# Blank rows in eight pieces, router weights behind x, scales in four groups, frames cleared late: the preparation stage of a two-layer kernel

## The chip, the cores and the metric

The kernel runs on one core of one Trainium2 chip. The metric is the device time of one execution in microseconds (us). Every engine (PE = TensorE, DVE = VectorE, ACT = ScalarE, POOL = GpSimd, SP = SyncE) runs its own stream of instructions and waits on semaphores for the others; SP does little but issue DMAs.

## The reference

The input x has 8 batches of 512 tokens of 128 features. Layer 0 is softmax attention with 16 heads plus a mixture of 8 experts, layer 1 is attention over the heads of a token plus an MLP with blockwise FP4 rounding. The stage that is changed computes only the beginning of layer 0:

```python
xn = _layernorm(x, axis=-1)                       # per token, 128 features
q = (xn @ Wq.T + bq); k = (xn @ Wk.T + bk); v = (xn @ Wv.T + bv)
xf = xn * rsqrt(mean(xn * xn) + eps) * ln_w       # input of the experts
logits = xf @ Wg + bg                             # 8 experts, top 2 of them
vals, idx = jax.lax.top_k(logits, 2); topk_w = softmax(vals)
x = x + attention(q, k, v) @ Wo.T + bo + sum over the 2 chosen experts
```

## The kernel before

Four stages follow each other, each in a block of its own that ends when all engines are through: preparation, attention of layer 0, experts, layer 1. `prep` is the preparation. x lies in `x_tok`, 32 tiles (NT) of 128 tokens, 4 tiles (TT) to a batch.

Its head: SP loads x (L238, 8 DMAs). ACT issues the 14 loads of weights and constants (L260, semaphore `weights_loaded`). DVE takes the moments of a batch's tiles (L343) and turns them into variances (`row_variance`, eight small operations L74 to L81). POOL computes the scales (`scales`, L307 to L312): 1/sqrt of the variance by a power operation (L307), three small operations, and a second power (L312). `norm` on DVE is three operations on 128x512 (L354, L362, L368) that give xn and xf of one batch. The first group of scales is for batch 0, the second for batches 1 and 2, the third for the five that are left.

Then the pipeline over eight batches, `pipelined(engine, 8, unroll, head, tail, step)`: the first and last steps are written out, the middle ones are a hardware loop. In step c PE transposes xn and xf (L481), makes q, k (L487), v (L491) and the router's logits (L498); ACT copies the transposed tiles to SBUF (L273, L277), then takes q and k out and splits each into three bf16 parts together with POOL and DVE (ACT L284, L287, L290; POOL L330, L333 for q; DVE L401, L408 for k); POOL keeps xf's rows (L324); DVE norms batch c+1, adds v's bias (L395) and stores the logits (L404). SP writes the parts to DRAM (L246, four DMAs of 192 KB a batch) and, after step 1, loads batch 0's query and key frames back (`load_qk`, L174 and L179, 18 DMAs). From batch 2 on ACT's L284 waits until the parts of batch c-2 are written, since it reuses their buffer.

Constants: PE and ACT begin step 0, and DVE begins its step 0, only when all 14 loads have landed. The frames are the attention's operands: QZ (queries, two buffers of 128x8192 bf16; zeroed by POOL L316 and by ACT L264) and KS (keys, set to one by POOL L315; only its last rows keep that value). `xs` is the DRAM table of rows for the experts; one DMA of 6 MB fills it with blank rows (L251), after SP's x loads.

Its tail: after the last batch DVE chooses the experts and counts places (L419 to L468), PE counts (L504, L505), ACT computes one exponential (L293), zeroes the value frame VA (L264) and sets its ones (L296).

Of the kernel before, what the change touches and what calls it, by code (L numbers as in the profile page):

```python
# [10 lines left out]
P = 128  # L11
# [41 lines left out]
def span(c, width):  # L53

    return bass.ds(c * width, width)
# [14 lines left out]
def build(nc, a, out):  # L70
# [33 lines left out]
    with ctx:  # L104
# [77 lines left out]
        def prep(v_all, xf_tok, lg, QZ, KS, VA, s_qk):  # L182
# [4 lines left out]
            with stage() as (st, sem):  # L187
                def t(name, shape, dt=FP32):
# [22 lines left out]
                cmp = t("cmp", [P, NS, E])  # L211
                of_slot = t("of_slot", [P, NS])
                loads = [(ident, a["ident"]), (wq, a["WqT"]), (wk, a["WkT"]), (wv, a["WvT"]), (wg, a["Wg"]), (lnw, a["lnw"]),
                         (bqk, a["bqk0"]), (bv, a["bv"].to_broadcast([P, F])), (bg, a["bg"].to_broadcast([P, E])),
                         (tok2, a["tok2"]), (iota, a["iota"].to_broadcast([P, E])), (tri, a["tri"]), (every, a["every"]),
                         (slot0, a["slot0"].to_broadcast([P, NS]))]

                s_w, s_x, s_hn, s_one = sem("weights_loaded"), [sem("first_x_loaded"), sem("x_loaded")], sem("half_neg_set"), sem("ones_set")
                s_frame, s_vframe = sem("frames_set"), sem("value_frame_zero")
# [14 lines left out]
                with nc.Block() as block:  # L234
                    @block.sync
                    def _(sp):
                        for c in range(B):
                            sp.dma_start(x_tok[:, c * TT:(c + 1) * TT, :],  # L238
                                         a["x"][c].rearrange("(i p) f -> p i f", p=P)).then_inc(s_x[min(c, 1)], 16)

                        def step(c, p, turn, edge):
                            for n, (scr, s_3) in enumerate(((qscr, s_q3), (kscr, s_k3))):
                                sp.wait_ge(s_3, c + 1)
                                dst = scr[bass.ds(c, 1)].rearrange("b h (s d) x t -> h (b d x) s t", d=D)
                                for hp in range(2):
                                    sp.dma_start(dst[hp], part[hp * 64:hp * 64 + 64, p, n, :, :]).then_inc(s_scr[p], 16)  # L246
                            if edge == 1:
                                sp.wait_ge(s_scr[0], WRITES)
                                sp.wait_ge(s_frame, 3)
                                load_qk(sp, QZ, KS, s_qk, 0, 0, (0, 1))  # L250
                        sp.dma_start(xs, a["blank"]).then_inc(s_cleared, 16)  # L251
                        pipelined(sp, B, 2, 2, 0, step)
                        for p in range(2):
                            sp.wait_ge(s_scr[p], WRITES * B // 2)
                        sp.wait_ge(s_cleared, 16)

                    @block.scalar
                    def _(act):
# [3 lines left out]

                        def zero(dst, done):
                            nc.scalar.mul(dst, unit_col[:, :].to_broadcast([P, dst.shape[1]]), 0.0).then_inc(done, 1)  # L264
                        zero(QZ[:, 1].rearrange("p a s t -> p (a s t)"), s_frame)
                        act.wait_ge(s_w, 16 * len(loads))

                        def step(c, p, turn, edge):
# [19 lines left out]
                            for n, (s_r, s_2) in enumerate(((s_qr, s_q2), (s_kr, s_k2))):  # L288
# [6 lines left out]
                        act.wait_ge(s_vframe, 1)  # L295
                        nc.scalar.mul(VA[:, :, :, 17:18].rearrange("p a b c -> p a (b c)"),  # L296
                                      unit_col[:, :].unsqueeze(2).to_broadcast([P, 2, TT * H]), 1.0).then_inc(s_frame, 1)

                    @block.gpsimd
                    def _(pool):  # L300
                        nc.gpsimd.memset(unit_col[:, :], 1.0).then_inc(s_one, 1)
                        nc.gpsimd.memset(half_neg, -0.5).then_inc(s_hn, 1)
                        link = Chain(pool, s_ps)

                        def scales(n, at):
                            pool.wait_ge(s_var, min(n, 2))
# [12 lines left out]
                        def step(c, p, turn, edge):  # L319
                            if edge == 1:  # L320
                                scales(3, slice(3 * TT, NT))
                            pool.wait_ge(s_rms, 3 if edge is None or edge >= 3 else (edge + 3) // 2)
# [12 lines left out]
                        pipelined(pool, B, 2, 2, 2, step)  # L335
                        pool.wait_ge(s_rows, B)

                    @block.vector
                    def _(dve):
                        link = Chain(dve, s_sm)  # L340

                        def moments(tile):
                            nc.vector.bn_stats(stats[:, bass.ds(tile, 1), :].rearrange("p a b -> p (a b)"),  # L343
                                               x_tok[:, bass.ds(tile, 1), :].rearrange("p a b -> p (a b)")).then_inc(s_st, 1)
# [34 lines left out]
                        dve.wait_ge(s_x[1], 16 * (B - 1))  # L379
                        with dve.Fori(1, B) as c:  # L380
                            for i in range(TT):
                                moments(c * TT + i)
                        dve.wait_ge(s_st, NT)
                        variance(slice(TT, NT), s_var)
                        dve.wait_ge(s_w, 16 * len(loads))
                        dve.wait_ge(s_rms, 2)

                        def step(c, p, turn, edge):
                            if edge == 2 - 1:
                                norm(c + 1, 1 - p, late=True)  # L390
                                dve.wait_ge(s_rms, 3)
                            elif edge is None or edge < B - 1:
# [6 lines left out]
                            if edge is None or edge >= 1:  # L399
# [10 lines left out]
                        pipelined(dve, B, 2, 2, 2, step)  # L410

                        step_ = Chain(dve, s_gate)
                        all_logits = [P, NT, E]
# [10 lines left out]
                            step_(nc.vector.tensor_tensor(onehot[:, :, :], ga[:, :, :], over(idx), ALU.is_equal))  # L424

                        dve.wait_ge(s_lgs, B)
                        first_of_largest(lg, ew[:, 0, :], ew[:, 1, :], oh1)
                        step_(nc.vector.scalar_tensor_tensor(gb[:, :, :], oh1[:, :, :], -3e38, lg[:, :, :], ALU.mult, ALU.add))
                        first_of_largest(gb, ew[:, 2, :], ew[:, 4, :], oh2)
# [41 lines left out]
                    def _(pe):  # L471
# [28 lines left out]
                            last.then_inc(s_lg, 1)  # L500
                        pipelined(pe, B, 2, 2, 2, step)
                        pe.wait_ge(s_chosen, 1)
                        chosen = ga[:, :, :].rearrange("p i e -> p (i e)")
                        nc.tensor.matmul(ps[:, 6, 0:NT * E], tri[:, :], chosen, start=True, stop=True)  # L504
                        nc.tensor.matmul(ps[:, 6, NT * E:2 * NT * E], every[:, :], chosen, start=True, stop=True).then_inc(s_count, 1)  # L505
# [1252 lines left out]
```

## Time and profile before

| | us |
|---|---|
| median of 3 runs | 1186.05 (1183.31 to 1186.92) |
| profiled execution, its own time | 1183.37 |
| span of that profile | 1181.6 |
| busy PE / DVE / ACT / POOL | 962.7 / 860.0 / 707.1 / 660.8 |
| preparation: start to SP's first issue of the attention stage | 117.62 |

All times in rows are microseconds from the span's start (a mean is in ns). A timeline row reads: start, duration, engine and line, operation, output<-input, shape, count, and in brackets how long the engine had been idle and what ended that. ACTq and SPq rows are DMA issues. A wait row reads: engine, what was waited for, total us, times, longest.

### The profile page before, as it was taken

How to read it: one execution, taken by the hardware profiler on the slowest of the kernel's cores; microseconds unless marked ns; L12 is line 12 of the kernel's file. 1: busy time of each engine (PE TensorE's matmuls, PEld its weight loads, DVE VectorE, ACT ScalarE, POOL GpSimd, SP SyncE). 2: the span in 40 equal slices, each digit the busy share in tenths (PEclk: the TensorE clock that was granted, in tenths of full speed). 3: DMA queues.
4: the chain of work that ended last, by engine and by line, in shares of the span. 5: the costliest groups of instructions: out<-in, count | busy, mean ns of one | idle time of the engine just before them, and what ended most of it. 6: DMA issues, size and time to landing. Idle time of an engine off the chain costs nothing. (4 is left out here: it accounts for less than half of the span.)

```text
span 1181.6 us, 17326 instructions
## 1 busy us (share of the span) xinstructions
PE 962.7 (81%) x4773; PEld 540.6 (46%) x4773; DVE 860.0 (73%) x1402; ACT 707.1 (60%) x1277; POOL 660.8 (56%) x616
## 2 busy tenths in 40 slices
PE   0663899899988999889778899989518999999995
PEld 0442122223232322223256677767305676667774
DVE  5467777777777777777267777777328999999993
ACT  2454166666666666666666767767315776676652
POOL 7642133333334331111247777777556999999995
PEclk9876599999999999999979999999759999999996
DMA  9253030302122120300054444343151110110000
GB/s 298 61 127 80 24 69 20 71 22 63 33 50 41 44 55 14 53 2 2 2 152 123 131 135 130 108 129 95 36 69 18 24 27 6 27 19 9 5 10 14
DMA packets 78177, 70.84 MB, mean 60 GB/s; under 512 B 14329, under 2 KB 68860, under 8 KB 77244
## 3 DMA queue, kind: packets, MB, share of 16 engines
q1 hardware_dynamic: 62652, 54.97, 18.1%
q0 software_dynamic: 13440, 14.56, 5.6%
q10 hardware_dynamic: 2016, 0.50, 0.2%
q8 instruction: 30, 0.49, 0.2%
q14 instruction: 39, 0.32, 0.1%
HBM read 50.86 MB, written 24.96 MB: 64 GB/s over the span
## 5 line engine op out<-in xcount | busy, mean ns | idle before, releaser
L739 DVE TENSOR_REDUCE mx_a<-ps 128x1 f32<-128x512 f32 x512 | 323.6, 682 | 111.2 <-PE ps L816 111.1
L681 ACT ACTIVATE PR_a<-ps 128x512 f32<-128x512 f32 x512 | 269.8, 602 | 94.6 <-PE ps L836 86.8
L836 PE MATMUL ps<-QZ,KS 99*128 99x512 bf16 x512 | 195.8, 388 | 39.2 <-ACT PR_a L681 38.6
L816 PE MATMUL ps<-KS,QZ 96*128 96x512 bf16 x512 | 204.4, 402 | 17.0 <-DMA bo_a<-in_bo 12.5
L156 POOL TENSOR_TENSOR mrow_a<-nm_a,unit_col 16x128 bf16<-16x128 f32 x32 | 12.4, 388 | 286.7 <-ACT nm_a L687 286.7
L1326 POOL TENSOR_TENSOR pv<-ex,qkv 128x2048 f32<-128x2048 f32 x32 | 150.7, 4710 | 11.6 <-ACT ex L1565 11.6
L848 PE MATMUL ps<-PR_a,VA 128*32 128x512 f32 x1024 | 139.2, 616 | 0.7 <-ACT PR_a L681 0.7
L816 PEld LDWEIGHTS ps<-KS,QZ 96*128 96x128 bf16 x512 | 50.5, 99 | 180.0 <-DVE mx_a L739 105.7
L979 POOL TENSOR_TENSOR w_lo_e<-raw_e,w_hi_e 128x512 fp32r<-128x512 f32 x69 | 89.2, 1307 | 65.1 <-ACT w_hi_e L1007 64.8
L1647 PE MATMUL ps<-prod,ident 128*128 128x256 f32 x512 | 114.2, 381 | 8.2 <-issue 7.6
L985 POOL DMA_INDIRECT ytok<-yt_e,dest_e x92 | 94.3, 1025 | 31.4 <-issue 24.0
L1647 PEld LDWEIGHTS ps<-prod,ident 128*128 128x128 f32 x512 | 96.0, 190 | 24.2 <-issue 11.6
L836 PEld LDWEIGHTS ps<-QZ,KS 99*128 99x128 bf16 x512 | 50.1, 99 | 102.9 <-ACT PR_a L681 64.5
L1123 PE MATMUL ps<-x_hi_e,w_hi_e 128*128 128x512 f32 x184 | 80.0, 435 | 19.3 <-DVE h_e L1073 19.3
L1445 DVE TENSOR_REDUCE o<-pv 128x128 f32<-128x2048 f32 x32 | 72.3, 2258 | 12.7 <-POOL pv L1326 12.7
L1073 DVE SCALAR_TENSOR_TENSOR h_e<-ps,bias_e,act_a_e 128x512 f32<-128x512 f32 x92 | 68.5, 745 | 15.4 <-ACT act_a_e L1025 13.6
L1046 ACT CAST h_hi_e<-h_e 128x512 fp32r<-128x512 f32 x92 | 57.0, 620 | 36.6 <-DVE h_e L1073 36.6
L1110 DVE TENSOR_TENSOR h_lo_e<-h_e,h_hi_e 128x512 fp32r<-128x512 f32 x92 | 73.7, 802 | 0.1
L1125 PE MATMUL ps<-x_hi_e,w_lo_e 128*128 128x512 f32 x184 | 73.4, 399 | 0.0
L1124 PE MATMUL ps<-x_lo_e,w_hi_e 128*128 128x512 f32 x184 | 73.1, 397 | 0.0
L651 POOL DMA_INDIRECT xs<-xf_tok,place x64 | 62.7, 979 | 16.4 <-issue 16.4
L161 DVE TENSOR_TENSOR prod<-ps,qkv 128x1792 f32<-128x1792 f32 x32 | 63.1, 2012 | 5.3 <-ACT qkv L1544 5.3
(236 smaller groups left out, 1783.8 us busy)
## 6 DMA issues: line engine op xcount, KB each, us to landing
QZ<-qscr SPq DMA_DIRECT2D x96, 64.0 KB
xs<-in_blank SPq DMA_DIRECT2D x1, 6072.0 KB, 23.0
xt_e<-xs SPq DMA_DIRECT2D x23, 264.0 KB, 3.9
raw_e<-in_W1a SPq DMA_DIRECT2D x23, 256.0 KB, 2.8
raw_e<-in_W1b SPq DMA_DIRECT2D x23, 256.0 KB, 3.3
raw_e<-in_W SPq DMA_DIRECT2D x23, 256.0 KB, 3.6
x_tok<-ytok POOLq DMA_DIRECT2D x16, 256.0 KB, 4.8
qscr<-part_p SPq DMA_DIRECT2D x16, 192.0 KB, 2.8
```

Source lines behind the costliest of these rows:

```text
L681: nc.scalar.activation(PR[:, u % 2, j, :], ps[:, pos % 3, :], ACT.Exp, scale=scale).then_inc(s_pr, 1)
L739: nc.vector.reduce_max(mx[:, g % 2, col:col + 1], ps[:, max_bank(g, u, i), :], AX.X).then_inc(s_mxr, 1)
L816: nc.tensor.matmul(ps[:, max_bank(g, u, i), :], q[:, qt * P:(qt + 1) * P], kk, start=True, stop=True).then_inc(s_mxp, 1)
L836: nc.tensor.matmul(ps[:, pos % 3, :], k[:, kt * P:(kt + 1) * P], q, start=True, stop=True).then_inc(s_sc, 1)
L848: last = nc.tensor.matmul(ps[32 * j:32 * j + 32, AVB, :], VA[:, p, kt * H + 4 * j + g, at:at + 32], PR[:, u % 2, j, :], start=(g % 2 == 0 ...
L979: nc.gpsimd.tensor_tensor(w_lo[s % NB][:, n, :], raw[s % 2][:, n, :], w_hi[s % NB][:, n, :].bitcast(FP32), ALU.subtract).then_inc(s_wlo, 1)
L985: nc.gpsimd.indirect_dma_start(out=ytok[:, :], out_offset=bass.IndirectOffsetOnAxis(ap=dest[:, s % 4, i:i + 1], axis=0), in_=yt[:, s % 2, ...
L1110: nc.vector.tensor_tensor(h_lo[:, ft, :], h32[:, ft % 2, :], h_hi[:, ft, :].bitcast(FP32), ALU.subtract).then_inc(s_lo, 1)
L1123: nc.tensor.matmul(out, hi, m_hi, start=start, stop=False)
L1125: return nc.tensor.matmul(out, lo, m_hi, start=False, stop=stop)
L1326: nc.gpsimd.tensor_tensor(pv[:, k, :].rearrange("p (h d g) -> p h d g", d=D, g=H), ex[:, j % 2, k, :].rearrange("p (h g) -> p h g", g=H).u ...
L1647: last = nc.tensor.matmul(ps[:, SC, k * HH:(k + 1) * HH], ident[:, :], prod[:, j % 2, k, d * HH:(d + 1) * HH], start=d == 0, stop=d == D - 1)
```

## The change

SP no longer issues the one DMA of blank rows behind x. It issues five constant loads that only the router needs there (they leave ACT's list, and have a semaphore of their own that DVE and PE await before the router), and an eighth of the blank rows behind each batch's part writes. The scales come in four groups (batch 0; 1, 2; 3, 4; 5 to 7), the variances in three (batch 0; 1, 2; 3 to 7); x has three semaphores to match. The moments' loop on DVE is unrolled. POOL's memset of KS shrinks to the 3 rows that keep it and moves behind the last batch; its memset of QZ's first half stands behind the second group of scales; ACT's zeroing of QZ's second half moves to the stage's end. Core of the diff (the first line on `zero(QZ[:, 1]` is ACT's, ahead of step 0, the second is the last of its stage):

```diff
-                         (tok2, a["tok2"]), (iota, a["iota"].to_broadcast([P, E])), (tri, a["tri"]), (every, a["every"]),
-                         (slot0, a["slot0"].to_broadcast([P, NS]))]
+                router_loads = [(tok2, a["tok2"]), (iota, a["iota"].to_broadcast([P, E])), (tri, a["tri"]), (every, a["every"]),
+                                (slot0, a["slot0"].to_broadcast([P, NS]))]
...
                                 load_qk(sp, QZ, KS, s_qk, 0, 0, (0, 1))
-                        sp.dma_start(xs, a["blank"]).then_inc(s_cleared, 16)
+                            part_rows = span(c, NS * CH // B)
+                            sp.dma_start(xs[part_rows, :], a["blank"][part_rows, :]).then_inc(s_cleared, 16)
+                        for dst, src in router_loads:
+                            sp.dma_start(dst[:, :], src).then_inc(s_wr, 16)
                         pipelined(sp, B, 2, 2, 0, step)
...
-                        zero(QZ[:, 1].rearrange("p a s t -> p (a s t)"), s_frame)
                         act.wait_ge(s_w, 16 * len(loads))
...
+                        zero(QZ[:, 1].rearrange("p a s t -> p (a s t)"), s_frame)
...
                         scales(1, slice(0, TT))
-                        nc.gpsimd.memset(KS[:, :, :, :], 1.0).then_inc(s_frame, 1)
-                        nc.gpsimd.memset(QZ[:, 0, :, :, :], 0.0).then_inc(s_frame, 1)
                         scales(2, slice(TT, 3 * TT))
+                        nc.gpsimd.memset(QZ[:, 0, :, :, :], 0.0).then_inc(s_zero, 1)
...
                             if edge == 1:
-                                scales(3, slice(3 * TT, NT))
+                                scales(3, slice(3 * TT, 5 * TT))
+                            if edge == 3:
+                                scales(4, slice(5 * TT, NT))
...
+                        pool.wait_ge(s_q3, B)
+                        nc.gpsimd.memset(KS[2 * KROWS:2 * KROWS + MROWS, :, :, :], 1.0).then_inc(s_frame, 1)
...
-                        with dve.Fori(1, B) as c:
-                            for i in range(TT):
-                                moments(c * TT + i)
+                        for r in range(TT, 3 * TT):
+                            moments(r)
+                        dve.wait_ge(s_st, 3 * TT)
+                        variance(slice(TT, 3 * TT), s_var)
+                        dve.wait_ge(s_x[2], 16 * (B - 3))
+                        for r in range(3 * TT, NT):
+                            moments(r)
                         dve.wait_ge(s_st, NT)
-                        variance(slice(TT, NT), s_var)
+                        variance(slice(3 * TT, NT), s_var)
```

On POOL, at the head of the stage, before the change (small_p holds means, variances and scales; var_ready is DVE's variance):

```order
L312 TENSOR_TENSOR small_p<-small_p 128x4 [waits pool_step]
L315 MEMSET KS 128x8192
L316 MEMSET QZ 128x8192
L307 TENSOR_TENSOR small_p<-small_p 128x8 [waits var_ready]
L309 TENSOR_TENSOR small_p<-small_p 128x8 [waits rstd_ready]
```

And with the change, on POOL at the same place:

```order
L316 TENSOR_TENSOR small_p<-small_p 128x8 [waits pool_step]
L320 MEMSET QZ 128x8192
L329 TENSOR_TENSOR xf_tok<-xnS_p,small_p 128x4x128 [waits xn_ready,rms_ready]
L335 TENSOR_TENSOR qkr_p<-qk_p,part_p 128x512 [waits q_part1]
L338 TENSOR_TENSOR part_p<-qkr_p,part_p 128x512 [waits q_part2]
L311 TENSOR_TENSOR small_p<-small_p 128x8 [waits var_ready]
```

The KS memset is gone from here, and the QZ memset stands between the second group of scales and POOL's part of step 0; the third group (8 columns of 20) is behind step 0.

On SP, from the x loads to the end of batch 0's writes, before the change (xs is the table of rows, qscr and kscr the parts in DRAM):

```order
L238 DMA x_tok<-in_x 128x4x128 x8
L251 DMA xs<-in_blank 96x16192
L246 DMA qscr<-part_p 64x3x512 [waits q_part3]
L246 DMA qscr<-part_p 64x3x512
L246 DMA kscr<-part_p 64x3x512 [waits k_part3]
L246 DMA kscr<-part_p 64x3x512
```

And with the change, on SP, from the end of step 1's frame loads to batch 2's writes:

```order
L179 DMA KS<-kscr 8x4096
L253 DMA xs<-in_blank 16x12144
L45 UNCONDITIONAL_BRANCH
L45 ISA
L247 ISA [waits q_part3]
L247 DMA qscr<-part_p 64x3x512
L247 ISA
L247 DMA qscr<-part_p 64x3x512
L247 DMA kscr<-part_p 64x3x512 [waits k_part3]
L247 DMA kscr<-part_p 64x3x512
```

The blank rows move from ahead of all part writes to behind each batch's; in step 1 the piece stands behind the 18 frame loads and ahead of batch 2's writes.

On ACT, at the end of the stage, before the change (VA is the value frame, router_gap DVE's difference of the two logits):

```order
L290 CAST part_p<-qkr_p 128x512 [waits k_rest]
L293 ACTIVATE ew_p<-ew_p 128x32 [waits router_gap]
L264 ACTIVATE VA<-unit_col 128x5248
L296 ACTIVATE VA<-unit_col 128x128 [waits value_frame_zero]
L234 UNCONDITIONAL_BRANCH
```

And with the change, on ACT at the same place:

```order
L293 CAST part_p<-qkr_p 128x512 [waits k_rest]
L296 ACTIVATE ew_p<-ew_p 128x32 [waits router_gap]
L268 ACTIVATE VA<-unit_col 128x5248
L299 ACTIVATE VA<-unit_col 128x128 [waits value_frame_zero]
L268 ACTIVATE QZ<-unit_col 128x8192
L235 UNCONDITIONAL_BRANCH
```

The zeroing of QZ is now the last thing that ACT does before the stage's closing barrier.

## Rows read from the trace of the kernel before

**Rows 1.** Who waited for whom, 0 to 125 us: total us, times, longest.
```profile
PE ps L481 <- DMA slot_p<-in_slot: 31.2, 1, 31.2
ACT qk_p L284 <- DMA kscr<-part_p: 8.0, 1, 8.0
DVE v_all L395 <- POOL small_p L312: 6.0, 1, 6.0
```
**Rows 2.** DMA issues, 0 to 130 us: count, KB each, median us from issue to landing.
```profile
xs<-in_blank SPq DMA_DIRECT2D x1, 6072.0 KB, 23.0
...
bg_p<-in_bg ACTq DMA_DIRECT2D x1, 4.0 KB, 5.8
```
**Rows 3.** DMA traffic of 14 to 28 us, nearly all of it the blank rows.
```profile
DMA packets 154, 5.00 MB, mean 357 GB/s; under 512 B 73, under 2 KB 77, under 8 KB 77
```
**Rows 4.** Timeline of the head, 0 to 31 us: start, us, engine and line.
```profile
4.32 0.87 DVE L343 BATCH_NORM_STATS2 stats_p<-x_tok 128x6 f32<-128x128 f32 x4 [4.32 <-DMA x_tok<-in_x]
4.58 0.46 ACTq L260 DMA_DIRECT2D bg_p<-in_bg  x1
...
10.45 7.03 ACT L264 ACTIVATE QZ<-unit_col 128x8192 bf16<-128x8192 f32 x1
...
11.05 0.69 DVE L368 TENSOR_TENSOR xfS_p<-xnS_p,small_p 128x512 f32<-128x512 f32 x1 [1.61 <-POOL small_p L312]
...
17.76 6.92 POOL L316 MEMSET QZ<- 128x8192 bf16 x1
...
21.71 3.00 DVE L75 TENSOR_SCALAR small_p<-small_p 128x28 f32<-128x28 f32 x1
...
26.15 1.64 POOL L307 TENSOR_TENSOR small_p<-small_p 128x8 f32<-128x8 f32 x1 [1.47 <-DVE small_p L81]
...
...
30.41 1.04 POOL L324 TENSOR_TENSOR xf_tok<-xnS_p,small_p 128x512 f32<-128x512 f32 x1
```
**Rows 5.** Timeline of steps 0 to 3, 36 to 62 us.
```profile
38.44 1.15 POOL L333 TENSOR_TENSOR part_p<-qkr_p,part_p 128x512 bf16<-128x512 f32 x1 [0.73 <-ACT part_p L290]
...
39.56 3.98 POOL L307 TENSOR_TENSOR small_p<-small_p 128x20 f32<-128x20 f32 x1
...
40.06 0.71 DVE L354 TENSOR_TENSOR xc_p<-x_tok,small_p 128x512 f32<-128x512 f32 x1
...
51.79 0.58 ACT L273 COPY xnT_p<-ps 128x512 f32<-128x512 f32 x1
...
55.99 1.48 POOL L330 TENSOR_TENSOR qkr_p<-qk_p,part_p 128x512 f32<-128x512 f32 x1 [1.96 <-ACT part_p L287]
...
59.20 0.58 ACT L273 COPY xnT_p<-ps 128x512 f32<-128x512 f32 x1
...
60.13 1.52 DVE L354 TENSOR_TENSOR xc_p<-x_tok,small_p 128x512 f32 x1
```
**Rows 6.** Timeline: SP's frame loads and batch 2's writes, ACT's step 4.
```profile
55.30 8.75 SPq L174 DMA_DIRECT2D QZ<-qscr  x12
...
68.83 1.30 SPq L246 DMA_DIRECT2D kscr<-part_p  x2
...
75.77 0.69 ACT L284 ACTIVATE qk_p<-ps,bqk_p 128x512 f32<-128x512 f32 x1 [7.99 <-DMA kscr<-part_p]
...
82.42 0.69 ACT L284 ACTIVATE qk_p<-ps,bqk_p 128x512 f32<-128x512 f32 x1 [1.62 <-issue]
```
**Rows 7.** Timeline of the tail, 98 to 118 us.
```profile
98.79 1.51 POOL L333 TENSOR_TENSOR part_p<-qkr_p,part_p 128x512 bf16<-128x512 f32 x1 [1.02 <-ACT part_p L290]
...
106.28 0.18 DVE L433 TENSOR_SCALAR ew_p<-ew_p 128x32 f32<-128x32 f32 x1
...
110.74 0.43 ACT L296 ACTIVATE VA<-unit_col 128x128 f32<-128x128 f32 x1
...
116.36 0.18 DVE L468 TENSOR_SCALAR slot_key<-of_slot_p 128x23 f32<-128x23 f32 x1
117.62 0.38 SPq L590 DMA_DIRECT2D wo_a<-in_WoT  x1
```

More of the change, by code:

```diff
@@ L213, in prep @@
                 loads = [(ident, a["ident"]), (wq, a["WqT"]), (wk, a["WkT"]), (wv, a["WvT"]), (wg, a["Wg"]), (lnw, a["lnw"]),
-                         (bqk, a["bqk0"]), (bv, a["bv"].to_broadcast([P, F])), (bg, a["bg"].to_broadcast([P, E])),
-                         (tok2, a["tok2"]), (iota, a["iota"].to_broadcast([P, E])), (tri, a["tri"]), (every, a["every"]),
-                         (slot0, a["slot0"].to_broadcast([P, NS]))]
-                s_w, s_x, s_hn, s_one = sem("weights_loaded"), [sem("first_x_loaded"), sem("x_loaded")], sem("half_neg_set"), sem("ones_set")
-                s_frame, s_vframe = sem("frames_set"), sem("value_frame_zero")
+                         (bqk, a["bqk0"]), (bv, a["bv"].to_broadcast([P, F])), (bg, a["bg"].to_broadcast([P, E]))]
+                router_loads = [(tok2, a["tok2"]), (iota, a["iota"].to_broadcast([P, E])), (tri, a["tri"]), (every, a["every"]),
+                                (slot0, a["slot0"].to_broadcast([P, NS]))]
+                s_w, s_wr, s_hn, s_one = sem("weights_loaded"), sem("router_weights_loaded"), sem("half_neg_set"), sem("ones_set")
+                s_x = [sem(f"x_loaded{n}") for n in range(3)]
+                s_zero, s_frame, s_vframe = sem("query_frame_zero"), sem("frames_set"), sem("value_frame_zero")
                 s_st, s_sm, s_var, s_ps = sem("stats_ready"), sem("small_step"), sem("var_ready"), sem("pool_step")
@@ L238, in _ @@
                             sp.dma_start(x_tok[:, c * TT:(c + 1) * TT, :],
-                                         a["x"][c].rearrange("(i p) f -> p i f", p=P)).then_inc(s_x[min(c, 1)], 16)
+                                         a["x"][c].rearrange("(i p) f -> p i f", p=P)).then_inc(s_x[min((c + 1) // 2, 2)], 16)
                         def step(c, p, turn, edge):
@@ L254, in _ @@
                             sp.wait_ge(s_scr[p], WRITES * B // 2)
-                        sp.wait_ge(s_cleared, 16)
+                        sp.wait_ge(s_cleared, 16 * B)
                     @block.scalar
@@ L305, in scales @@
                         def scales(n, at):
-                            pool.wait_ge(s_var, min(n, 2))
+                            pool.wait_ge(s_var, min(n, 3))
                             nc.gpsimd.tensor_tensor(rstd[:, at], var_eps[:, at], half_neg[:, at], ALU.pow).then_inc(s_rstd, 1)
@@ L314, in _ @@
                         scales(1, slice(0, TT))
-                        nc.gpsimd.memset(KS[:, :, :, :], 1.0).then_inc(s_frame, 1)
-                        nc.gpsimd.memset(QZ[:, 0, :, :, :], 0.0).then_inc(s_frame, 1)
                         scales(2, slice(TT, 3 * TT))
+                        nc.gpsimd.memset(QZ[:, 0, :, :, :], 0.0).then_inc(s_zero, 1)
                         def step(c, p, turn, edge):
                             if edge == 1:
-                                scales(3, slice(3 * TT, NT))
-                            pool.wait_ge(s_rms, 3 if edge is None or edge >= 3 else (edge + 3) // 2)
+                                scales(3, slice(3 * TT, 5 * TT))
+                            if edge == 3:
+                                scales(4, slice(5 * TT, NT))
+                            pool.wait_ge(s_rms, 4 if edge is None or edge >= 5 else (edge + 3) // 2)
                             pool.wait_ge(s_xn, c + 1)
@@ L334, in step @@
                                                     ALU.subtract).then_inc(s_q3, 1)
-                        pipelined(pool, B, 2, 2, 2, step)
+                        pipelined(pool, B, 2, 4, 2, step)
+                        pool.wait_ge(s_q3, B)
+                        nc.gpsimd.memset(KS[2 * KROWS:2 * KROWS + MROWS, :, :, :], 1.0).then_inc(s_frame, 1)
                         pool.wait_ge(s_rows, B)
@@ L342, in moments @@
                         def moments(tile):
-                            nc.vector.bn_stats(stats[:, bass.ds(tile, 1), :].rearrange("p a b -> p (a b)"),
-                                               x_tok[:, bass.ds(tile, 1), :].rearrange("p a b -> p (a b)")).then_inc(s_st, 1)
+                            nc.vector.bn_stats(stats[:, tile, :], x_tok[:, tile, :]).then_inc(s_st, 1)
                         def variance(at, done):
@@ L378, in _ @@
                         norm(0, 0, first=True)
[L379 to L382 removed]
+                        dve.wait_ge(s_x[1], 16 * 2)
+                        for r in range(TT, 3 * TT):
[5 more added lines that the diff above has]
+                            moments(r)
                         dve.wait_ge(s_st, NT)
[L384 removed]
+                        variance(slice(3 * TT, NT), s_var)
                         dve.wait_ge(s_w, 16 * len(loads))
@@ L388, in step @@
                         def step(c, p, turn, edge):
-                            if edge == 2 - 1:
-                                norm(c + 1, 1 - p, late=True)
+                            if edge == 2:
                                 dve.wait_ge(s_rms, 3)
-                            elif edge is None or edge < B - 1:
+                            if edge is None:
+                                dve.wait_ge(s_rms, 4)
+                            if edge is None or edge < B - 1:
                                 norm(c + 1, 1 - p, late=edge is None or edge >= 1)
@@ L409, in step @@
                                                     ALU.subtract).then_inc(s_k3, 1)
-                        pipelined(dve, B, 2, 2, 2, step)
+                        pipelined(dve, B, 2, 4, 2, step)
                         step_ = Chain(dve, s_gate)
@@ L426, in _ @@
                         dve.wait_ge(s_lgs, B)
+                        dve.wait_ge(s_wr, 16 * len(router_loads))
                         first_of_largest(lg, ew[:, 0, :], ew[:, 1, :], oh1)
@@ L502, in _ @@
                         pe.wait_ge(s_chosen, 1)
+                        pe.wait_ge(s_wr, 16 * len(router_loads))
                         chosen = ga[:, :, :].rearrange("p i e -> p (i e)")
```

2 lines of the change are left out of this document (1 added, 1 removed).

## The prediction, made before the changed kernel ran

> **What bounds the kernel now.** I read the page's slices first. The change touches only the preparation, which ends when SP issues the attention's first load at 117.62 [rows 7]; the 1060 us behind it keep their instructions. So the question is when that issue comes. The waits of the first 125 us say what holds the stage [rows 1]: PE does nothing for 31.2 us, until the last constant load has landed; DVE waits 6.0 us in step 1 for POOL's scales; ACT waits 8.0 us for a batch's parts to reach DRAM. The DMA table says why the first is so long: the blank rows take 23.0 us, while the ninth load of ACT's list (`bg`, issued at 4.58) needs 5.8 [rows 2, 4]. The loads behind it in the list queue beside 6 MB. The timeline then gives the order inside the head and the steps.
>
> **Part 1, the constants.** Nine loads remain ahead of step 0; the last lands at 4.58 + 5.8 = 10.4 [rows 2, 4]. PE and ACT then do their part of batch 0 between about 11 and 18, beside DVE's moments. This takes the 31.2 us wait off PE, but DVE and POOL decide what it is worth. The five router loads need only be there 80 us later: nothing.
>
> **Part 2, DVE and POOL at the head.** DVE ends batch 0's norm at 11.74, as before [rows 4]. Eight moments at 0.22 us (four took 0.87) end at 13.5. A variance takes some 0.3 for its first two operations and 1.44 for the rest with the hand-over to POOL (24.71, L75's end, to 26.15), so POOL begins the second scales at 15.25; these last 4.26 (26.15 to 30.41), so they end at 19.5, and the QZ memset of 6.92 follows, to 26.45. DVE meanwhile takes 20 moments (4.4 us) and reaches L75 of the last variance at 19.8. Here is the catch: before, L75 took 3.00 us and ended at 24.71, when POOL's memset ended (17.76 + 6.92 = 24.68) [rows 4]. Its own work on 28 elements can't be that; a 128x23 TENSOR_SCALAR takes 0.18 [rows 7]. So a TENSOR_SCALAR does not run beside a POOL memset; in the new order it stands 0.3 us behind the memset's start and waits all of it, to 26.45. Even if it got in first, L80 and L81 would be caught.
>
> From 26.45: the rest of the variance, 1.44. POOL now runs its step 0 at the same time, L324 (1.04) and L330 (about that of L333, 1.15) [rows 4, 5], both reading two operands, against DVE's small two-operand ones. That such pairs wait for each other shows at 60.13: L354 takes 1.52 beside POOL's L324, against 0.71 when POOL runs a power [rows 5]. I add 1.7 for two such waits: variance done at 29.5. Norm of batch 1: 1.5 beside L333, then two of 0.69 [rows 4] and gaps, to 32.5. Bias of v and k's rest, 0.69 each with gaps, to 34.0; ACT's cast of k's rest about 0.6, like its copy's 0.58 [rows 5]; ACT copies xn of batch 1 at **34.6**.
>
> **Part 3, scales in four groups.** In step 1 the third group has 8 columns, so 4.26 us and not twice the 3.98 of a 20-column power and more [rows 5]. It runs from 30.6 to 34.9 (L333 ahead of it ends at 29.4 + 1.15), before anyone needs it. DVE's 6.0 us wait goes. The fourth group (12 columns, between, about 5.5) is on POOL in step 3 and is needed at step 4, which the DMA wait of part 4 holds longer. Step 1 then costs what an unstalled slow-clock step cost, 59.20 − 51.79 = 7.4 [rows 5]: ACT copies batch 2's xn at 34.6 + 7.4 = 42.0, where it was 51.79. **Gain 9.8.** Bounds: 6.5 (rival A) and 12.5 (rival B).
>
> **Part 4, blank rows in pieces.** A piece is 759 KB. The rate of the blank rows alone is 357 GB/s [rows 3], so 0.777 MB takes 2.2 us of all 16 DMA engines, plus 0.6 of SP's time. Behind most batches this is free: a batch's own writes keep the DMA engines some 3 us of a step of 7. But in step 1 the piece stands behind the 18 frame loads, issued from 55.30, and ahead of batch 2's writes, whose last pair was issued at 68.83 and on which ACT's step 4 waited until 75.77 [rows 6]. That queue was full to the end of the wait, so 2.2 us more in it delay ACT's L284 by 2.2. **Loss 2.2**; bounds 0 (the DMA engines take the writes first) and 5 (piece and issue in full, and part of the next piece). Steps 5 to 7: batch 3's writes land at most two pieces later than before, some 4.4, and L284 of step 5 stood 6.65 behind that of step 4 [rows 6]: nothing.
>
> **Part 5, the tail.** ACT ended at 110.74 + 0.43 = 111.17; DVE at 116.54, and the next stage's issue came 1.08 after that [rows 7]. With the zeroing of QZ, 7.03 [rows 4], ACT ends at 118.2 in the old count: 1.7 after DVE. **Loss 1.7.** It is new on the path. The KS memset begins after POOL's last L333 (100.30 in the old count). No row has a memset of 3 partitions; between next to nothing and the 6.92 of 128x8192 I take 6.92, as it has the same elements to a partition. It ends at 107.2, and holds DVE's L433 (106.28) for 0.9 [rows 7]. ACT's 1.7 hides that.
>
> **Sum.** −9.8 + 2.2 + 1.7 = **−5.9 us**. The profiled execution's own time was 1183.37 (span 1181.6, 1.8 around it), so 1177.5 in its terms. It lay 2.7 under the median 1186.05; the same step under the median gives 1180.1. I predict **1180**.
>
> **Rivals.**
> A. *The port lock is worse than counted.* In scales 3, both powers (1.64 each) run beside DVE's norm of batch 1. If DVE waited for each, batch 1 comes 3.3 later, the gain is 2.6: 1183.4 in the median's terms, no change. Against it: L354 took 0.71 beside POOL's 3.98 us power, and ended while the power still ran. The Trainium skill (SBUF — State Buffer, section "SBUF: two separate sides") states that a VectorE operation with two SBUF inputs and a GpSimd operation that reads SBUF exclude each other for the whole instruction. The trace agrees for L354 against L324 (1.52), and not for the powers. By the rule the sum would be −2.6, by the rows −5.9. Chance 0.16.
>
> B. *DVE is not caught by the memset* (POOL starts it later, or L75 to L81 pass). DVE is ready 7 us earlier, but POOL's order stands: memset to 26.45, step 0 to 30.6, scales to 34.9, L324 of batch 1 to 36.1. Only then L330, which in the forecast comes 4.2 (51.79 to 55.99) [rows 5] behind the copy at 34.6, at 38.8. So 2.7 more: −8.6, 1177.4. Against: L75's 3.00 us. Chance 0.12.
>
> C. *Slower.* Place: SP's queue, from step 1 on. A piece reads and writes DRAM, and the part writes go there too; if beside them a piece costs double, 4.4 us, plus the 3 of the writes, a step needs 7.4 of DMA time, and every step from 4 to 7 (6.65 to 7.4 apart) is held by ACT's wait for writes two batches back. At 5.8 a piece it is 8.8 against 7.0: step 4 loses 5.8, the four steps 1.8 each, 7.2; −9.8 + 5.8 + 7.2 + 1.7 = +4.9, 1191. It decides from about 4.5 a piece. Against: 357 GB/s was reached with nothing else to do, but also with 65 KB packets like these. Chance 0.09.
>
> D. *A small version of C*: only step 4 loses more, 5 to 6 us for two pieces and issue: −2.5, 1183.5, no change. Chance 0.10.
>
> E. *The change doesn't do what it says*, a constant still lands late: no gain at the head, 1.7 + 2.2 lost, less the 4.3 of smaller scales: 1185.7. `bg` landed within 5.8 before, so 0.03.
>
> Forecast 0.50. Its own range is 1177 to 1182.5. The measurement can tell about 0.3%, 3.6 us, from no change. Faster: forecast and B, less the forecast's slow edge, 0.61. Same: A, D, E and that edge, 0.30. Slower: C, 0.09. Range 1175 to 1186: B and the spread of single runs (1183.31 to 1186.92) below, A, D and E above; C is left out.
>
> **What would show it.** PE's first transpose near 11 us, not 31; the second variance's L75 ending with the QZ memset near 26.5; ACT's copy for batch 2 near 42; v's bias in step 1 without a wait for scales; ACT's DMA wait in step 4 still there and longer than 8.0; the attention's first issue near 111.7, with ACT's QZ row ending about 1.1 before it. Wrong if the copy comes before 39 or after 45, if later steps wait for part writes, or if the stages behind the preparation change.

## The result and the profile after

| | before | changed |
|---|---|---|
| median of 6 runs, us | 1184.68 | 1173.81 |
| profiled execution, own time / span | 1183.37 / 1181.6 | 1174.48 / 1172.7 |
| SP's first issue of the attention stage | 117.62 | 108.35 |
| PE's first product of the attention | 120.96 | 111.72 |

The ratio is 0.9911 (95% interval 0.9891 to 0.9932): faster by 8 to 13 us. I had forecast 5.9 less, 1180 with a range of 1175 to 1186. The direction held, the size was too small. 9.2 us of the gain lie in the preparation; from PE's first product to the end the traces have 1060.6 us before and 1061.0 after. In the other kernels below, whose later stages are the same, that stretch was 1057.5 to 1065.5, so a whole time read from one run carries some 4 us that no edit explains. I therefore compare positions in the preparation and give the ratios of the whole times, with their 95% intervals, as a check; a gain of 1 or 2 us in the preparation doesn't show in them.

The waits of the changed kernel, 0 to 118 us, against [rows 1]:

```profile
POOL qkr_p L335 <- ACT part_p L290: 14.1, 5, 8.5
...
PE ps L493 <- DMA bg_p<-in_bg: 10.8, 1, 10.8
...
ACT qk_p L287 <- DMA kscr<-part_p: 8.1, 1, 8.1
```

PE's wait of 31.2 us has become one of 10.8, for the ninth constant. DVE's wait for scales is gone. ACT's wait for part writes has stayed. DVE in the head, a timeline (start, us, engine and line), against [rows 4]:

```profile
19.13 0.18 DVE L75 TENSOR_SCALAR small_p<-small_p 128x20 f32<-128x20 f32 x1
19.34 0.19 DVE L76 TENSOR_TENSOR small_p<-stats_p 128x20 f32<-128x20 f32 x1
...
20.22 6.05 DVE L80 TENSOR_SCALAR small_p<-small_p 128x20 f32<-128x20 f32 x1
26.31 0.97 DVE L81 TENSOR_SCALAR small_p<-small_p 128x20 f32<-128x20 f32 x1
27.19 0.68 DVE L360 TENSOR_TENSOR xc_p<-x_tok,small_p 128x512 f32<-128x512 f32 x1
27.90 1.52 DVE L368 TENSOR_TENSOR xnS_p<-xc_p,small_p 128x512 f32<-128x512 f32 x1
```

POOL beside it, and again in step 3:

```profile
19.32 6.93 POOL L320 MEMSET QZ<- 128x8192 bf16 x1
26.20 1.04 POOL L329 TENSOR_TENSOR xf_tok<-xnS_p,small_p 128x512 f32<-128x512 f32 x1
...
46.59 2.72 POOL L311 TENSOR_TENSOR small_p<-small_p 128x12 f32<-128x12 f32 x1
...
51.10 2.30 POOL L316 TENSOR_TENSOR small_p<-small_p 128x12 f32<-128x12 f32 x1
53.37 1.04 POOL L329 TENSOR_TENSOR xf_tok<-xnS_p,small_p 128x512 f32<-128x512 f32 x1
```

The memset shut DVE out until 26.2, as forecast, but at L80 and not at L75. Six of the variance's eight operations (L74 to L79) were done by then. Only L81 (0.97 us) and one of norm's three (L368, 1.52 us) then met POOL. ACT's steps, against [rows 5, 6]:

```profile
32.28 0.58 ACT L276 COPY xnT_p<-ps 128x512 f32<-128x512 f32 x1
...
40.24 0.58 ACT L276 COPY xnT_p<-ps 128x512 f32<-128x512 f32 x1
...
47.74 0.58 ACT L276 COPY xnT_p<-ps 128x512 f32<-128x512 f32 x1
...
56.63 0.58 ACT L276 COPY xnT_p<-ps 128x512 f32<-128x512 f32 x1
...
65.92 0.69 ACT L287 ACTIVATE qk_p<-ps,bqk_p 128x512 f32<-128x512 f32 x1 [8.12 <-DMA kscr<-part_p]
```

Batch 2's copy is 11.55 earlier (51.79 to 40.24), step 4's L287 9.85 earlier (75.77 to 65.92). Step 3 took 8.9 us where it had taken 7.4, with the fourth scales in it. The tail, against [rows 7]:

```profile
89.67 6.92 POOL L342 MEMSET KS<- 3x8192 bf16 x1
...
95.59 1.04 DVE L445 TENSOR_SCALAR ew_p<-ew_p 128x32 f32<-128x32 f32 x1
...
100.29 7.02 ACT L268 ACTIVATE QZ<-unit_col 128x8192 bf16<-128x8192 f32 x1
...
106.02 0.18 DVE L480 TENSOR_SCALAR slot_key<-of_slot_p 128x23 f32<-128x23 f32 x1
108.35 0.38 SPq L603 DMA_DIRECT2D wo_a<-in_WoT  x1
```

The memset of three rows took as long as that of 128 (6.92 us). It holds the router's first TENSOR_SCALAR, L445, to its end (1.04 us for 0.18). ACT ends at 107.31, 1.1 behind DVE.

### The profile page after: what moved, and what is told of

Read it like the earlier page. It is cut to its first block and busy times, and to the rows that moved or that the text cites. A ratio compares the mean times of both kernels' runs of the same rounds, so it can differ in the third digit from the quotient of the medians.

```text
span 1172.7 us, 17258 instructions
## 1 busy us (share of the span) xinstructions
PE 966.4 (82%) x4773; PEld 542.7 (46%) x4773; DVE 866.5 (74%) x1410; ACT 707.7 (60%) x1277; POOL 664.7 (57%) x621
## 5 line engine op out<-in xcount | busy, mean ns | idle before, releaser
L156 POOL TENSOR_TENSOR mrow_a<-nm_a,unit_col 16x128 bf16<-16x128 f32 x32 | 12.5, 390 | 287.0 <-ACT nm_a L700 287.0
```

## The experiments

Step c begins with ACT's copy of xn of batch c. Below, "copy 1" and "copy 2" are ACT's copies of xn of batches 1 and 2, "L287" the first such row of step 4 whatever its line, "issue" SP's first of the attention and "product" PE's first there. Changed kernel: copy 1 at 32.28, copy 2 at 40.24, L287 at 65.92, issue 108.35, product 111.72.

### The constants alone, in the kernel before

```diff
-                         (tok2, a["tok2"]), (iota, a["iota"].to_broadcast([P, E])), (tri, a["tri"]), (every, a["every"]),
-                         (slot0, a["slot0"].to_broadcast([P, NS]))]
+                         ]
...
+                        for dst, src in router_loads:
+                            sp.dma_start(dst[:, :], src).then_inc(s_wr, 16)
                         sp.dma_start(xs, a["blank"]).then_inc(s_cleared, 16)
```

> The kernel before, with the change's first part alone: nine constant loads ahead of step 0, the five router loads on SP behind x and ahead of the blank rows (one DMA as before). 'End' is SP's first issue of the attention stage, 117.62 us before and 108.35 with the whole change; ACT copies batch 1 at 39.14 and 32.28, batch 2 at 51.79 and 40.24. Theory 1 (POOL's and DVE's order in the head takes back most of what the constants free): PE begins near 11, but L75 ends with POOL's second memset as before, POOL's scales for batch 1 end near 30.4; ACT copies batch 1 near 35 and batch 2 near 46.7, since the 20-column scales stay; the end is near 112.6, about half of the 9.3 us. Theory 2 (the constants are the whole gain): batch 2 near 41, the end below 109.5.

Measured: copy 2 at 47.37, L287 71.19, issue 114.39, product 118.06; ratio to before 0.9968 (0.9949 to 0.9987). Of the 9.3 us at the issue the constants give 3.2, and 4.4 of the 11.55 at copy 2. Theory 1 holds against theory 2, though the end is 1.8 later than it said (a third of the gain and not half): steps 5 and 6 ran 8.6 and 7.1 us. Removing a 20 us wait from PE gives 3 where POOL and DVE were nearly as late.

### Three groups of scales

```diff
-                                scales(3, slice(3 * TT, 5 * TT))
-                            if edge == 3:
-                                scales(4, slice(5 * TT, NT))
+                                scales(3, slice(3 * TT, NT))
```

> The changed kernel, but with three groups of scales again, the third of 20 columns ahead of POOL's step 1. Theory 1 (the split is worth what POOL's longer pass costs step 1, less what the fourth group costs step 3, since step 3's loss is hidden by ACT's wait for part writes anyway): ACT copies batch 2 near 44.8 (40.24), step 3 takes 7.4 and not 8.9, ACT's L287 of step 4 is near 70.4 (65.92), the end near 112.8. Theory 2 (the split only moves POOL's work from step 1 to step 3): the end within 1 us of 108.35.

Measured: copy 2 at 43.05, L287 68.76 (both 2.8 later), issue 110.71, product 114.08; 0.9949 (0.9919 to 0.998). The third group's first and last rows, of 8 columns in the changed kernel and of 20 here (with DVE's norm of batch 2 between them):

```profile
31.13 2.08 POOL L311 TENSOR_TENSOR small_p<-small_p 128x8 f32<-128x8 f32 x1
...
35.34 1.67 POOL L316 TENSOR_TENSOR small_p<-small_p 128x8 f32<-128x8 f32 x1
```

```profile
31.26 3.98 POOL L311 TENSOR_TENSOR small_p<-small_p 128x20 f32<-128x20 f32 x1
...
33.14 0.69 DVE L358 TENSOR_TENSOR xc_p<-x_tok,small_p 128x512 f32<-128x512 f32 x1
...
33.86 0.69 DVE L366 TENSOR_TENSOR xnS_p<-xc_p,small_p 128x512 f32<-128x512 f32 x1
...
34.59 0.69 DVE L372 TENSOR_TENSOR xfS_p<-xnS_p,small_p 128x512 f32<-128x512 f32 x1
...
36.29 3.57 POOL L316 TENSOR_TENSOR small_p<-small_p 128x20 f32<-128x20 f32 x1
```

The split is worth 2.4 us at the issue and not the 4.4 that I expected: the group takes 8.6 us here, and with 8 columns, beside DVE, it takes 5.9 and not 4.3. Step 3, which has no scales here, took 5.7 us and not 8.9, but L287 is still as late as copy 2: ACT's wait for part writes hides what the fourth group costs. Both theories missed in size; the split does not merely move work.

### The forecast's case made true

```diff
+                        for r in range(NT - 4, NT):
+                            nc.vector.bn_stats(spare[:, r - NT + 4, :], x_tok[:, r, :]).then_inc(s_st, 1)
...
```

> The changed kernel, with four moments computed a second time (into a spare tile) ahead of DVE's last variance, so that its L75 comes after POOL's QZ memset has begun and not 0.2 us before, the case that the prediction took. With the change ACT copies batch 1 at 32.28, SP's first issue of the attention is at 108.35, PE's first product there at 111.72. Theory 1 (which operation of the variance is shut out decides how many small ones then meet POOL's step 0): L75 ends with the memset near 26.2, L76 and L77 take about 1 us each beside POOL, the variance ends near 29, ACT copies batch 1 at 34.0 to 34.6, PE's first product near 113.5. Theory 2 (the work costs only itself, 0.8 us, or nothing, since DVE waits for the memset anyway): the copy at 32.3 to 33.1.

DVE of this kernel, timeline:

```profile
19.95 6.37 DVE L75 TENSOR_SCALAR small_p<-small_p 128x20 f32<-128x20 f32 x1
26.35 0.99 DVE L76 TENSOR_TENSOR small_p<-stats_p 128x20 f32<-128x20 f32 x1
27.37 1.06 DVE L77 TENSOR_TENSOR small_p<-small_p 128x20 f32<-128x20 f32 x1
28.46 0.19 DVE L78 TENSOR_TENSOR small_p<-stats_p 128x20 f32<-128x20 f32 x1
...
29.22 1.63 DVE L361 TENSOR_TENSOR xc_p<-x_tok,small_p 128x512 f32<-128x512 f32 x1
```

This is the prediction's head, row for row: L75 caught, two waits of about 1 us, the variance done at 29.3 (29.5 in the prediction), norm's first operation stretched, copy 1 at 34.06 (34.6), copy 2 at 42.71 (42.0). The issue is at 110.24, the product at 113.60, both 1.9 later than with the change. The added moments themselves take 0.8 us, and DVE waits for the memset's end anyway. Theory 1 holds. By positions this kernel's gain over the one before is 7.4 us at the issue. Its ratio is 0.9954 (0.9937 to 0.9972), 5.4 us; that this is close to the forecast's 5.9 is no confirmation, since by ratios this kernel and the changed one lie 5.1 us apart, of which the positions have only 1.9.

### No TENSOR_SCALAR in the variance

```diff
-        link(nc.vector.tensor_scalar(mean, tmp_a, 0.5, None, ALU.mult))
+        link(nc.vector.scalar_tensor_tensor(mean, tmp_a, 0.5, unit_col[:, :].to_broadcast([P, mean.shape[1]]), ALU.mult, ALU.mult))
...
-        link(nc.vector.tensor_scalar(var, var, 1.0 / F, None, ALU.mult))
-        nc.vector.tensor_scalar(var_eps, var, 1e-5, None, ALU.add).then_inc(done, 1)
+        one = unit_col[:, :].to_broadcast([P, var.shape[1]])
+        link(nc.vector.scalar_tensor_tensor(var, var, 1.0 / F, one, ALU.mult, ALU.mult))
+        nc.vector.scalar_tensor_tensor(var_eps, var, 1e-5, one, ALU.add, ALU.mult).then_inc(done, 1)
```

> The changed kernel, but the three TENSOR_SCALAR operations of each variance are SCALAR_TENSOR_TENSOR with a column of ones as second operand. With the change, L80 of the last variance took 6.05 us beside POOL's QZ memset (19.32 to 26.25). Theory 1 (only a one-input DVE operation is shut out by a memset; two-input ones are shut out by POOL operations that read): no DVE operation of the last variance takes over 0.3 us, DVE's norm of batch 1 ends near 23 and not 30.2; POOL's own order then bounds: ACT copies batch 1 near 30.1 (32.3 with the change), the end is 1.5 to 2.5 us earlier, 106 to 107. Theory 2 (a POOL memset holds any DVE operation that comes late in it): some operation still ends at 26.2 and the end stays at 108.4.

POOL and DVE of this kernel:

```profile
19.12 6.93 POOL L321 MEMSET QZ<- 128x8192 bf16 x1
...
20.04 0.18 DVE L81 SCALAR_TENSOR_TENSOR small_p<-small_p,unit_col 128x20 f32<-128x20 f32 x1
20.25 0.18 DVE L82 SCALAR_TENSOR_TENSOR small_p<-small_p,unit_col 128x20 f32<-128x20 f32 x1
20.37 0.69 DVE L361 TENSOR_TENSOR xc_p<-x_tok,small_p 128x512 f32<-128x512 f32 x1
```

The same values, in the same 0.18 us each, straight through the memset: which operation it is decides. TENSOR_TENSOR rows (L361 here) run through it too. Copy 1 comes at 29.24, copy 2 at 38.77, issue 106.77, product 110.13 (1.6 earlier); ratio 0.9917 (0.9884 to 0.9951), which is too wide to show the 1.6. Theory 1 holds, and with it the arithmetic of the prediction's rival B: with DVE free, POOL's order gives 3.0 at copy 1 and only 1.5 at copy 2, where the gain over the kernel before is 13.0 (12.5 in B).

### QZ's first half zeroed by ACT, none of it by POOL

POOL's memset goes, and ACT gets a line of its own for the same half, ahead of its step 0:

```diff
+                        zero(QZ[:, 0].rearrange("p a s t -> p (a s t)"), s_zero)
...
-                        nc.gpsimd.memset(QZ[:, 0, :, :, :], 0.0).then_inc(s_zero, 1)
```

> The changed kernel, but QZ's first half is zeroed by ACT ahead of step 0 and not by POOL. Theory 1 (POOL's 6.9 us memset is the head's bound twice: it stands ahead of POOL's step 0 and shuts out DVE's last variance): DVE's norm of batch 1 ends near 23, ACT copies batch 1 near 25 (32.3 with the change) and batch 2 near 32.5 (40.2), everything behind shifts, the end is near 100.7. Theory 2 (the head's slack is taken up elsewhere, by ACT's own step 0 that now begins at 14 or by the writes that step 4 awaits): the end gains less than 3 us, 105.5 to 108.4.

Measured: copy 1 at 26.78, copy 2 at 34.37, L287 60.10, issue 104.52, product 108.15; 0.9872 (0.9841 to 0.9903). Between the theories: the kernel is 5.9 us ahead at copy 2 and still 5.8 at L287, but only 3.8 at the end. Step 3 took 9.9 us, which the shorter step 2 (6.0 for 7.5) made up for. The 2.0 us go behind L287, in steps 5 (8.6 for 7.5) and 6 (6.9 for 6.0, at a mean PE clock of 0.75 and not 1.00).

### QZ's second half zeroed early

ACT's own zeroing moves from behind its last step to ahead of step 0:

```diff
+                        zero(QZ[:, 1].rearrange("p a s t -> p (a s t)"), s_frame)
...
-                        zero(QZ[:, 1].rearrange("p a s t -> p (a s t)"), s_frame)
```

> The changed kernel, but ACT zeroes QZ's second half ahead of step 0, as before the change. With the change ACT ends at 107.31 and DVE at 106.20, the next stage's first issue is at 108.35. Theory 1 (ACT's last 7.0 us are on the path by the 1.1 us that they exceed DVE): the end is at 107.3, and nothing at the head moves, since POOL reaches q's rest of batch 0 only at 27.2. Theory 2 (ACT's step 0, pushed to 14 to 21 us, delays batch 0): ACT copies batch 1 later than 32.3 and the end stays at 108.4 or moves back. If the KS memset on POOL mattered on DVE, the 0.9 us by which it stretches the first TENSOR_SCALAR of the router is still in this end.

Measured: copy 1 at 31.97, copy 2 at 40.44, issue 106.38, product 109.89; 0.9913 (0.9881 to 0.9944). In the tail alone, the issue stands 1.25 us behind DVE's last end and no longer 2.15: 0.9 of the expected 1.1. The other 1.1 of the 2.0 at the issue came in the steps; why is open. Theory 1 holds for the tail.

### The blank rows in one DMA

All blank rows stand behind the router loads, in SP's order, and none behind the part writes:

```diff
-                            part_rows = span(c, NS * CH // B)
-                            sp.dma_start(xs[part_rows, :], a["blank"][part_rows, :]).then_inc(s_cleared, 16)
...
+                        sp.dma_start(xs, a["blank"]).then_inc(s_cleared, 16)
```

> The changed kernel, but the blank rows again in one DMA, behind x and the router loads; the rest as changed. 'End' is SP's first issue of the attention stage: 117.62 us before, 108.35 with the change, where ACT's step 4 waits 8.1 us for batch 2's part writes. Theory 1 (the piece ahead of batch 2's writes costs what it moves, some 2 us): the wait is 6 to 6.5 us, the end near 106.5. Theory 2 (the pieces cost nothing, the wait is that of the 18 frame loads' issue alone): the wait stays at 8.0 and the end at 108.4. Theory 3 (the pieces are what the gain comes from, since the 6 MB held other transfers up): the end goes back by 2 us or more, to 110 or later.

The waiting row of this kernel, from the timeline:

```profile
63.42 0.69 ACT L286 ACTIVATE qk_p<-ps,bqk_p 128x512 f32<-128x512 f32 x1 [5.41 <-DMA kscr<-part_p]
```

Its steps 5 and 6, by windows (stretch and its length; busy us of PE, PE's loads, DVE, ACT and POOL, each with its rows; PE's granted clock; share and GB/s of the DMAs):

```profile
67.30:75.90 8.60, 7.34 (x28) 5.04 (x28) 5.88 (x7) 4.77 (x9) 5.41 (x5) 0.64 0.36 92
75.90:83.00 7.10, 6.28 (x28) 4.14 (x28) 4.14 (x7) 4.85 (x9) 2.57 (x3) 0.76 0.45 112
```

The same two steps of the changed kernel:

```profile
69.80:77.30 7.50, 6.70 (x28) 4.38 (x28) 5.24 (x7) 4.83 (x10) 4.31 (x4) 0.67 0.74 215
77.30:83.30 6.00, 4.59 (x28) 3.40 (x28) 5.38 (x7) 4.72 (x9) 3.92 (x4) 1.00 0.93 263
```

L287 comes 2.5 earlier (the piece's price; 2.2 forecast), but the issue only 0.3, at 108.04, and the product, at 112.07, is 0.35 later; ratio 0.9917 (0.9886 to 0.9948). Steps 5 and 6 took 15.7 us against 13.5. In step 6 the same 28 matmul rows kept PE busy 6.28 us at a mean clock of 0.76 and 4.59 at 1.00 (2.4 GHz). In step 5 the mean clocks are nearly the same (0.64 and 0.67), and POOL and DVE were busier as well (5.41 and 5.88 us for 4.31 and 5.24), so its 1.1 us are not shown to be the clock's. Theory 1 holds for the wait and fails for the end; theory 3 is out: the pieces are not where the gain comes from.

### The frame loads last, and only the query loads last

In the first run all 18 frame loads go from step 1 to behind the last part writes:

```diff
-                            if edge == 1:
-                                sp.wait_ge(s_scr[0], WRITES)
-                                sp.wait_ge(s_zero, 1)
-                                load_qk(sp, QZ, KS, s_qk, 0, 0, (0, 1))
...
+                        load_qk(sp, QZ, KS, s_qk, 0, 0, (0, 1))
```

In the second the key loads stay where they were:

```diff
-                                load_qk(sp, QZ, KS, s_qk, 0, 0, (0, 1))
+                                load_qk(sp, QZ, KS, s_qk, 0, 0, (1,))
...
+                        load_qk(sp, QZ, KS, s_qk, 0, 0, (0,))
```

> The changed kernel, but SP issues the 18 frame loads of batch 0 behind all part writes and not behind step 1's. Theory 1 (ACT's 8.1 us wait in step 4 comes from these loads' 11 us of issue and their bytes ahead of batch 2's writes, and with the wait goes a stretch at half clock for PE): no DMA wait in ACT, steps 4 to 7 take 6 to 7.5 us each; the router begins near 82.5 (90.08); the loads' issue fits beside the router; the end is near 101 (108.35). Theory 2 (the wait only moves: the loads at the end hold the attention's first product): the router begins earlier, but SP's issue or PE's first product of the attention, 111.72 with the change, comes less than 3 us earlier.

> The changed kernel, but only batch 0's six key loads (2.3 us of SP) stay behind step 1; the twelve query loads (8.7 us) are issued behind all part writes. With all 18 loads last, SP's first issue of the attention came at 101.74, but PE's first product only at 107.90, since bo and the keys landed late. Theory 1 (step 4's wait is SP's issue of the query loads; the late landing is the six key loads of 128 and more packets each in the queue at once): no or under 2 us of DMA wait in step 4, the router begins near 83.5, SP's first issue near 101.7 and PE's first product 3.4 us behind it, near 105. Theory 2 (the landing of the query loads holds the product just as much): it stays within 1 us of 107.9.

Measured: with all 18 last, no DMA wait in step 4, router from 83.49, issue 101.74, but product 107.90; 0.9912 (0.9878 to 0.9947). The load of bo, behind which PE's first product waits, landed after 5.7 us; in the changed kernel it took 2.9. With the queries last alone: no wait, router from 85.31 (step 4 took 8.6), issue 103.56, product 106.91, again 3.35 behind it; 0.988 (0.9848 to 0.9912). SP's issue of the query loads and of batch 2's last writes in the changed kernel, and of the same writes in the second run:

```profile
43.75 8.72 SPq L174 DMA_DIRECT2D QZ<-qscr  x12
...
57.50 1.49 SPq L247 DMA_DIRECT2D kscr<-part_p  x2
```

```profile
50.07 1.30 SPq L247 DMA_DIRECT2D kscr<-part_p  x2
```

So the wait in step 4 comes from the query loads. Their issue alone puts the writes 7 to 8 us back; what their bytes add is not separated. Key loads put last delay the product by some 3 us. Theory 1 in both, with steps slower than expected.

### Two versions that combine them

One DMA of blank rows, no TENSOR_SCALAR in the variance, QZ's first half by ACT and second by POOL ahead of all; the frame loads all last, then only the query loads.

> What the runs so far point to, together: the changed kernel with the blank rows in one DMA behind x and the router loads; each variance with SCALAR_TENSOR_TENSOR for TENSOR_SCALAR; QZ's first half zeroed by ACT ahead of step 0, its second by POOL as the first thing of the stage; the 18 frame loads behind all part writes. Theory 1 (the pieces of gain add up): ACT copies batch 2 near 34 (34.37 with ACT's zeroing alone), no DMA wait in step 4, the router begins near 76, the end is at 92.5 to 95, and the whole at about 1160. Theory 2 (POOL's scales in step 3 and PE's clock give part of it back): step 3 takes near 10 us and the steps behind it over 8, the end at 98 or later.

> The version that the runs point to: blank rows in one DMA behind x and the router loads, SCALAR_TENSOR_TENSOR in the variances, QZ's first half zeroed by ACT ahead of step 0 and its second by POOL first of all, key loads of batch 0 behind step 1, query loads behind all part writes. The same with all loads last had SP's first issue at 98.87 and PE's first product at 107.21. Theory 1: the issue near 98.5, the product near 102, 9 to 10 us before that of the changed kernel (111.72), the whole near 1163. Theory 2 (the landing of the last query loads, issued from about 86 to 95, holds it): the product at 105 or later.

The first: copy 2 at 36.59, router from 81.68, issue 98.87, product 107.21; 1169.16 us, 0.9865 (0.9835 to 0.9895). Its theory 2 holds for the end and for step 3 (9.6 us, and step 1 took 8.7), not for the steps behind it (7.1, 6.0, 7.5); the product was held as above. The second: copy 2 at 35.55, issue 98.27, product 101.89; 1164.06 us, ratio 0.9847 (0.9816 to 0.9877). It is the fastest here. Its first product comes 9.8 us before that of the changed kernel; by the ratios to the kernel before, 0.9847 against 0.9911, it is 7.6 us below.

## Why the prediction was wrong in size

The sum was −9.8 + 2.2 + 1.7 = −5.9; the trace has −9.27 at the issue. The prediction's own signs of being wrong did not appear: copy 2 at 40.24 lies between 39 and 45, no later step waited for part writes, the later stages took the same time. By the prediction's own steps:

- **Part 1, constants at 10.4:** right (10.8). That DVE and POOL decide what it is worth: right, the edit alone gave 3.2.
- **Part 2, the failed step.** It is "it stands 0.3 us behind the memset's start and waits all of it", with the two terms behind the memset, 1.44 for the rest of the variance and 1.7 for two waits. DVE's moments came closer together than I took (0.20 us each and not 0.22), so L75 came at 19.13, the memset at 19.32. In the five other kernels with this head L75 stood 0.18 or 0.19 ahead as well. I wrote that if L75 got in first, "L80 and L81 would be caught", and gave that case no time of its own. L80 was caught, but behind the memset only L81 was left, and the variance took 1.0 us to its end, at 27.3, where I had 3.1, to 29.5. That is nearly all of the 2.3 us at copy 1 (32.28 for 34.6). Step 1 gave 0.6 of it back, so the gain at copy 2 was mis-sized, 9.8 for 11.55. The kernel in which the step is true confirms the step and its terms (variance done at 29.3, copy 1 at 34.06), and is 1.9 later at the issue. So the step accounts for about 1.9 of the 3.4 us that the forecast lacked there, not for all of them.
- **Part 3:** the wait for scales went, and the split is worth 2.4. Step 1 took 7.96 and not 7.4, as POOL's group ran beside DVE (5.9 for 4.26) and q's rest waited for POOL. Step 3's longer scales cost 1.5 and were hidden by the DMA wait, as said.
- **Part 4:** the trace has −1.70 from copy 2 to L287; taking the pieces away gave 2.5. I had 2.2: right for the piece. That steps 5 to 7 neither gain nor lose was wrong, by luck of the clock: from L287 to the router's start the changed kernel took 24.16 us and the one before 25.00. Step 5 was 0.4 slower, and the last step, shown here before and after (columns as above), 1.2 faster:

```profile
92.77:100.77 8.00, 5.36 (x20) 3.36 (x20) 3.37 (x5) 4.92 (x9) 4.89 (x4) 0.78 0.39 99
```

```profile
83.31:90.08 6.77, 3.67 (x20) 2.62 (x20) 3.62 (x5) 4.92 (x9) 4.94 (x5) 1.00 0.80 231
```

  The same 20 matmul rows kept PE busy 5.36 us at a mean clock of 0.78 and 3.67 at 1.00. No run sets the clock alone, so that it made the difference is read from these rows and not tested.

- **Part 5:** 1.42 (10.69 at the router's start, 9.27 at the issue) for 1.7. The KS memset cost 0.86 on DVE, hidden behind ACT, as said.

Sum of the misses: 1.75 at copy 2, 0.5 to L287, 0.84 to the router, 0.28 in the tail, 3.4 in all and all on one side. The rest between 9.3 and the 10.9 of the medians is inside the ratio's interval, and its cause is open.

Of the rivals, A (and the rule that it named) is out as a price. It has both powers of scales 3 beside norm of batch 1, but that norm took 2.96 us beside POOL's L335 and was over before the third scales began. In the kernel with three groups, all of norm of batch 2 (33.14 to 35.28) lay within POOL's power of 3.98 us, and its three operations took 0.69 us each: DVE did not wait for the power. C and D are out: no later step waited for writes, and step 4 lost 1.7 to 2.5 us and not 5. B did not occur in the change, and its arithmetic held at copy 2 when it was made to occur. E is out by part 1.

## What to carry to other kernels

Where a long operation of one engine shuts out single operations of another, the time hangs on which of them comes first, by tenths of a microsecond; forecast both orders and put both in the range, and better, take away the operation that can be shut out. A wait that is removed from one engine is worth only what the next-latest engine lets through (here 3 us at the stage's end for 20 of PE's wait). And work moved behind a stage's last dependency is on the path as soon as it outlasts the engine that used to end last.

## What the runs showed of the hardware that I had not expected

- A POOL memset of 3 x 8192 bf16 took 6.92 us, the same as one of 128 x 8192 (changed kernel).
- A DVE SCALAR_TENSOR_TENSOR with a broadcast second operand took 0.18 us in the middle of a POOL memset; the TENSOR_SCALAR of the same values at that place took 6.05 us in the changed kernel, to the memset's end.
- The 20 matmul rows of the last step kept PE busy 3.67 us at a mean clock of 1.00 and 5.36 at 0.78, and the step took 6.77 and 8.00 us. With the DMA wait in step 4 shortened by 2.7 us, the two steps behind it ran at 0.64 and 0.76 in place of 0.67 and 1.00 and took 2.2 us longer; that the shorter wait was the cause is not shown.
- With six key loads put last, a 64 KB load issued behind them landed after 5.7 us, and after 7.9 in the first combined version; with the key loads early it took 2.9 to 3.2.
